# Root bits with nodes on partitions, turns by a matmul, and kept transposed rows in a routed feed-forward and Taylor attention kernel

**Trace summary.** How to read it: one execution, slowest core, us unless ns; L and a number is a source line. 1 busy time by engine, 2 the same in 40 slices (tenths; PEclk the granted TensorE clock), 3 DMA queues, 4 the chain that set the end, 5 groups by cost and what they waited for, 6 DMA issues and landing times.

```text
span 735.8 us, 16151 instructions
## 1 busy us (share of the span) xinstructions
PE 566.6 (77%) x4430; PEld 458.6 (62%) x4431; DVE 426.2 (58%) x1285; ACT 261.0 (35%) x657; POOL 373.4 (51%) x455
## 2 busy tenths in 40 slices
PE   0056769999997779997999998899996672588870
PEld 0055256666766568896889887677784441477760
DVE  5756696777774336664566665366776631266650
ACT  0011235655563124443444444354442130222210
POOL 5623487777770430018771200577651677077773
PEclk9985579999999989999999999799998775699985
DMA  7998915544540484459765543212200632554410
GB/s 225 337 284 269 282 47 141 125 120 124 154 99 1 70 307 131 134 138 299 224 179 143 150 128 115 86 53 80 71 18 1 242 136 106 138 149 130 133 33 0
DMA packets 126765, 103.07 MB, mean 140 GB/s; under 512 B 10213, under 2 KB 115842, under 8 KB 125936
## 3 DMA queue, kind: packets, MB, share of 16 engines
q10 hardware_dynamic: 58480, 37.39, 18.1%
q1 hardware_dynamic: 54608, 35.00, 16.8%
q0 software_dynamic: 13648, 30.32, 13.2%
HBM read 49.82 MB, written 48.58 MB: 134 GB/s over the span
## 4 chain that ended last, share of the span: by engine, by line
PE 47%; DVE 15%; issue 11%; DMA 10%; POOL 8%; ACT 4%; ACTq 1%; DVEq 1%; SPq 0%; POOLq 0%
PE psum L1333 8%; PE psum L1366 7%; POOL out L522 5%; DVE arena L310 4%; DMA rows<-slots 4%; PE psum L1222 4%; POOL slots_f L515 3%; PE psum L1315 3%; DMA stage<-token_rows 3%; PE psum L1415 3%; PE psum L1348 3%; PE psum L1231 2%; PE psum L1332 2%; PE psum L1205 2%; DVE path L601 2%
## 5 line engine op out<-in xcount | busy, mean ns | idle before, releaser
L455 POOL DMA_INDIRECT slots<-token_rows,dest x96 | 106.0, 1105 | 36.9 <-issue 29.0
L1333 PE MATMUL psum<-arena,leaf_place 128*128 x504 | 116.6, 316 | 0.4
L1366 PE MATMUL psum<-arena,leaf_place 128*128 x504 | 116.8, 316 | 0.0
L459 POOL DMA_INDIRECT sort_then_gather<-sorted_out,dest x64 | 60.5, 945 | 84.4 <-DMA sorted_out<-leaf_place 54.5
L1315 PE MATMUL psum<-eye,rows 128*128 128x128 f32 x252 | 70.3, 285 | 31.4 <-DMA rows<-slots_f 19.9
L1366 PEld LDWEIGHTS psum<-arena,leaf_place 128*128 128x128 f32 x504 | 80.0, 200 | 4.7
L1333 PEld LDWEIGHTS psum<-arena,leaf_place 128*128 128x128 f32 x504 | 79.8, 198 | 4.8
L522 POOL DMA_INDIRECT out<-leaf_place,arena x63 | 61.9, 983 | 36.1 <-DVE leaf_place L762 18.1
L310 DVE TENSOR_TENSOR arena<-arena 128x480 f32<-128x480 f32 (+14 forms) x210 | 72.4, 423 | 11.1 <-ACT arena L940 10.8
L742 DVE TENSOR_SCALAR low<-psum 128x21 bf16<-128x21 f32 x84 | 15.5, 185 | 96.3 <-PE psum L1333 96.1
L1348 PE MATMUL psum<-eye,leaf_place 128*128 128x128 f32 x252 | 70.2, 282 | 0.0
(11 more groups left out here) (200 smaller groups left out, 1234.9 us busy)
## 6 DMA issues: line engine op xcount, KB each, us to landing
rows<-slots SPq DMA_DIRECT2D x63, 192.0 KB
sorted_out<-leaf_place ACTq DMA_DIRECT2D x63, 192.0 KB
slots_f<-unused_row ACTq DMA_DIRECT2D x6, 1349.2 KB, 9.8
slots<-unused_row ACTq DMA_DIRECT2D x8, 1008.0 KB
arena<-in_w POOLq DMA_DIRECT2D x16, 272.0 KB, 5.7
arena<-in_w POOLq DMA_DIRECT2D x16, 256.0 KB, 5.7
arena<-slots_f SPq DMA_DIRECT2D x21, 193.5 KB
slots<-unused_row ACTq DMA_DIRECT2D x1, 4032.0 KB
```

Source lines behind the costliest of these rows:

```text
L455: pool.indirect_dma_start(slots[r], bass.IndirectOffsetOnAxis(ap=dest[:, t, r:r + 1], axis=0), xn_all[:, t, :], None).then_inc(scattered[r ...
L459: pool.indirect_dma_start(to, None, sorted_out[r], bass.IndirectOffsetOnAxis(ap=at[:, tile, r % QKV:r % QKV + 1], axis=0)).then_inc(done, 16)
L1333: last = T.matmul(to, rowsT[b][:, t * P:(t + 1) * P], w1_v[:, bass.ds(g * COLS, COLS)], start=False, stop=True)
L1366: last = T.matmul(to, hidT[b][:, t * P:(t + 1) * P], w2_v[:, bass.ds(g * D, D)], start=False, stop=True)
```

**Timings so far.**

- median of three executions: 737.22 us (734.47 to 739.44)
- profiled execution, its own time: 737.45 us
- its span in the trace: 735.8 us
- PE busy: 566.6 us, 77%
- DVE busy: 426.2 us, 58%
- POOL busy: 373.4 us, 51%
- ACT busy: 261.0 us, 35%

**Computes.**

```python
xn = layernorm(x)
out = x + taylor_attention(xn) + ffn(xn)

# taylor_attention: 8 heads of 16, q and k expanded to 1, x, x*x products; no softmax
kv_state = einsum('bhnd,bhne->bhde', k, v)
out = einsum('bhnd,bhde->bhne', q, kv_state) / maximum(den, EPS)

# ffn: four binary trees (q, k, v, f), depth 8: 255 nodes, 256 leaves of width 16
node = 0
for _ in range(8):
    logit = einsum('bsd,bsd->bs', xn, nw[node]) + nb[node]
    node = 2 * node + 1 + (logit > 0)
leaf = node - 255
h = act(xn @ w1[leaf] + b1[leaf])
y = h @ w2[leaf] + b2[leaf]
# q, k, v from three trees; y = xn + softmax(q k^T) v; the fourth tree on y
```

**Change tried.** The logits of a batch are now computed with the 96 root nodes on the partitions and the 512 tokens along the row: one comparison per batch with a threshold per partition (`limit`) gives 0 or 1 per node and token. A matmul with a constant table (`turns`: 1 for a turn to the right on the way to a group, -1 for a turn to the left, and 1 minus the number of right turns in the row of a node whose bit is always 1) gives 1 for the group that a token is in and 0 or less for the others; a Relu makes it the one-hot row. TensorE reads the normalised rows without a staging copy. The transposed rows of all batches are kept (seven in the place of the first tree's second weights, which are now loaded late), and the Taylor stage reads them. The biases are loaded on ScalarE's queue at the start, and the loads of their parts for the first tree come after the counting. The slots are cleared by three transfers from a tile of 672 zeros, issued by SyncE once the input has arrived. Some constants are set by VectorE instead of GpSimd.

```diff
@@ sync
-            sp.dma_start(bias_rest, bias).then_inc(s["bias_in"], 16)
+            sp.dma_start(limit[:, :], nbroot.rearrange("o n -> n o")[0:NODES, :]).then_inc(s["root_in"], 16)
+            sp.dma_start(turns_raw[:, :], turns).then_inc(s["root_in"], 16)
...
-            with sp.Fori(0, BATCH // 2) as it:
-                for b in range(2):
-                    sp.wait_ge(s["xn_ready"], it * 2 + b + 1)
-                    sp.wait_ge(two["r_tr"][b], it)
-                    sp.dma_start(stage[b][:, :, :], xn_all[:, bass.ds((it * 2 + b) * TPB, TPB), :]).then_inc(
-                        two["r_staged"][b], 16)
-
-            sp.wait_ge(two["r_tr"][0], BATCH // 2)
-            with sp.Fori(0, EARLY) as it:
-                sp.wait_ge(s["t_tr"], it)
-                sp.dma_start(stage[0][:, :, :], xn_all[:, bass.ds(it * TPB, TPB), :]).then_inc(s["t_staged"], 16)
-            sp.dma_start(xn_late[:, :, :], xn_all[:, EARLY * TPB:BATCH * TPB, :]).then_inc(s["late_staged"], 16)
+            sp.wait_ge(two["x_in"][1], 16)
+            sp.wait_ge(s["zeros_made"], 1)
+            for r in range(QKV):
+                clear_slots(sp, r)
+            w1_v, w2_v, _, _ = weights(0)
+            sp.dma_start(w1_v, w1[0], max_dma_last_dim=8192).then_inc(w_in[0], 16)
+            sp.wait_ge(s["t_q"], EARLY)
+            sp.dma_start(w2_v, w2[0], max_dma_last_dim=8192).then_inc(w_in[0], 16)
+    def clear_slots(eng, r):
+        eng.dma_start(slots[r].rearrange("(p k) d -> p (k d)", p=P).rearrange("p (n c) -> p n c", c=ZERO_COLS),
+                      zeros.unsqueeze(1).broadcast_to([P, SLOT_TILES * D // ZERO_COLS, ZERO_COLS])).then_inc(s["zeroed"], 16)
@@ gpsimd
-            pool.wait_ge(s["bias_stored"], 16 * PARTS)
-            load_biases(pool, 0)
 
             count.update(base=count["n"], per=TPB, n=0)
             with pool.Fori(0, BATCH) as it:
...
-            pool.wait_ge(s["zeroed"], 16 * (1 + (QKV - 1) * BATCH // 2))
+            pool.wait_ge(s["bias_stored"], 16 * PARTS)
+            load_biases(pool, 0)
+            pool.wait_ge(s["zeroed"], 16 * QKV)
@@ vector
+            def root_bits(n):
+                b, turn = of_batch(0, n)
+                dve.wait_ge(two["r_logit"][b], turn + 1)
+                if n >= 2:
+                    dve.wait_ge(s["r_score"], n - 1)
+                V.tensor_scalar(right[b][:, :], bank(2 + b)[0:NODES, :], limit[:, :], None, ALU.is_gt).then_inc(
+                    two["r_bits"][b], 1)
+
+            LEAD = 4
+            for n in range(LEAD):
+                normalise(n)
+            dve.wait_ge(s["turns_ready"], 1)
+            for n in range(BATCH):
+                root_bits(n)
+                if n + LEAD < BATCH:
+                    normalise(n + LEAD)
...
-            with dve.Fori(0, BATCH // 2) as it:
-                count["turn"] = it
-                for b in range(2):
-                    dve.wait_ge(two["r_logit"][b], it + 1)
-                    route(step, bank(2 + b, TPB * QKV * GROUPS), 0, QKV, it * 2 + b, (two["r_bits"][b], it + 1), onehot, s["onehot"])
@@ scalar
-            act.wait_ge(s["unused_ready"], 1)
-            act.wait_ge(s["attn_w_in"], 48)
-            act.dma_start(slots[0].rearrange("(p k) d -> p k d", p=P),
-                          unused_row[:, 0:D].unsqueeze(1).broadcast_to([P, SLOT_TILES, D])).then_inc(s["zeroed"], 16)
+            act.dma_start(bias_rest, bias).then_inc(s["bias_in"], 16)
...
-            pieces = BATCH // 2
-            with act.Fori(0, pieces) as it:
-                for r in range(1, QKV):
-                    act.dma_start(slots[r].rearrange("(a p k) d -> a p k d", a=pieces, p=ZERO_PARTS)[bass.ds(it, 1)].rearrange(
-                        "a p k d -> p (a k) d"), unused_row[0:ZERO_PARTS, 0:D].unsqueeze(1).broadcast_to(
-                            [ZERO_PARTS, SLOTS // pieces // ZERO_PARTS, D])).then_inc(s["zeroed"], 16)
-                for b in range(2):
-                    act.wait_ge(two["r_tr"][b], it + 1)
-                    act.wait_ge(two["r_logit"][b], it)
-                    A.copy(stageT[b][:, :], bank(b)).then_inc(two["r_xT"][b], 1)
+            def root_rows_back(n):
+                b, turn = of_batch(0, n)
+                act.wait_ge(two["r_tr"][b], turn + 1)
+                A.copy(xT[n], bank(b)).then_inc(two["r_xT"][b], 1)
+
+            def groups_hot(n):
+                act.wait_ge(s["r_score"], n + 1)
+                A.activation(onehot[:, n * TPB:(n + 1) * TPB, :], bank(4 + n % 2, TPB * NODES).rearrange(
+                    "p (t g) -> p t g", g=NODES), ACT.Relu).then_inc(s["onehot"], 1)
...
             def rows_back(i):
-                act.wait_ge(s["t_tr"], i + 1)
-                act.wait_ge(s["t_q"], i)
-                A.copy(stageT[0][:, :], bank(0)).then_inc(s["t_xT"], 1)
@@ tensor
-            def root_rows_t(it, k):
+            def root_rows_t(n):
...
-                    last = T.transpose(bank(b)[:, t * P:(t + 1) * P], stage[b][:, t, :], eye[:, :])
+                    last = T.transpose(bank(b)[:, t * P:(t + 1) * P], xn_all[:, n * TPB + t, :], eye[:, :])
...
-                logits(stageT[b], bank(2 + b, TPB * QKV * GROUPS), 0, QKV, two["r_logit"][b])
+                T.matmul(bank(2 + b)[0:NODES, :], wroot_sb[:, 0:NODES], xT[n], start=True, stop=True).then_inc(
+                    two["r_logit"][b], 1)
...
+            def root_scores(n):
...
+                for t in range(TPB):
+                    last = T.matmul(bank(4 + b)[:, t * NODES:(t + 1) * NODES], right[b][:, t * P:(t + 1) * P], turns_bf[:, :],
+                                    start=True, stop=True)
+                last.then_inc(s["r_score"], 1)
...
             def taylor(i, first=False, last=False):
 
-                if not last:
-                    rows_t(i + 1)
...
-            with pe.Fori(0, EARLY - 2) as it:
-                taylor(it + 1)
+            for i in range(1, EARLY - 1):
+                taylor(i)
```

More of the change, by code:

```diff
@@ L42 @@
 SLOTS = SLOT_TILES * P
-ZERO_PARTS = 126
+ZERO_COLS = 672
 PIECES_F, ZERO_PARTS_F = 6, 112
@@ L67, with build @@
 assert all((h * FEAT) // P == h and ((h + 1) * FEAT - 1) // P == h + 1 for h in range(PACK))
-def build(nc, x, w1, w2, bias, wroot, nbroot, wqkv, gamma, wout, out):
+def build(nc, x, w1, w2, bias, wroot, nbroot, turns, wqkv, gamma, wout, out):
     def sb(name, shape, dt=FP32):
@@ L105, in build @@
     stage = [sb(f"stage_{b}", [P, TPB, D]) for b in range(2)]
-    stageT = [sb(f"stageT_{b}", [P, SEQ]) for b in range(2)]
-    bits = sb("bits", [P, TPB * QKV, TOPN, 2], BF16)
-    path = [sb(f"path_{l}", [P, TPB * QKV, 2 ** l], BF16) for l in range(1, TOP)]
+    xT_late = sb("xT_late", [P, SEQ])
+    feat_0 = sb("feat_0", [P, SEQ])
+    bits = sb("bits", [P, TPB, TOPN, 2], BF16)
+    path = [sb(f"path_{l}", [P, TPB, 2 ** l], BF16) for l in range(1, TOP)]
+    NODES = QKV * GROUPS
+    right = [sb(f"right_{b}", [NODES, SEQ], BF16) for b in range(2)]
+    turns_raw = sb("turns_raw", [NODES, NODES])
+    turns_bf = sb("turns_bf", [NODES, NODES], BF16)
+    limit = sb("limit", [NODES, 1])
     oh_cols, pre_cols = TILES * QKV * GROUPS // 2, (TILES + 1) * QKV * GROUPS // 2
@@ L163, in build @@
     qfeat = cut(TPB * HEADS * FEAT).rearrange("p (t h f) -> p t h f", t=TPB, h=HEADS)
-    featT = [[stageT[1][:, :], stage[1][:, :, :].rearrange("p t d -> p (t d)")] if half == 0 else [] for half in range(2)]
+    featT = [[feat_0[:, :], stage[1][:, :, :].rearrange("p t d -> p (t d)")] if half == 0 else [] for half in range(2)]
     for half in range(2):
         featT[half] += [cut(SEQ, min(P, HFEAT - c * P)) for c in range(len(featT[half]), CHUNKS)]
+    zeros = cut(ZERO_COLS)
+    xT = [weights(0)[1][:, n * SEQ:(n + 1) * SEQ] for n in range(EARLY)] + [xT_late[:, :]]
     assert cut_at[0] <= W_COLS + TILES * D
@@ L174, in build @@
     feat_weight = cut(FEAT)
-    xn_late = sb("xn_late", [P, TPB, D])
     batch_scale = sb("batch_scale", [P, TPB])
@@ L237, in build @@
         "count_ready_f", "pad_ready_f", "gcol_ready_f", "grow_ready_f", "group_ready_f", "dest_ready_f", "prefixed_f",
-        "t_staged", "late_staged", "t_tr", "t_xT", "t_scale", "t_kv", "t_kv_out", "t_ksquares", "t_kfeat", "t_q", "t_q_out",
+        "r_score", "t_scale", "t_kv", "t_kv_out", "t_ksquares", "t_kfeat", "t_q", "t_q_out",
         "t_qsquares", "t_qfeat",
@@ L243, in build @@
         "a_ykeep", "a_ytr", "a_yT",
-        "a_logit", "a_bits", "a_z", "zeroed_f", "unused_ready", "ones_again")}
+        "a_logit", "a_bits", "a_z", "zeroed_f", "zeros_made", "unused_ready", "turns_ready", "ones_again")}
     two = {n: [sem(f"{n}_{b}") for b in range(2)] for n in (
-        "x_in", "r_staged", "r_tr", "r_xT", "r_logit", "r_bits", "rank", "picked", "rank_f", "picked_f",
+        "x_in", "r_tr", "r_xT", "r_logit", "r_bits", "rank", "picked", "rank_f", "picked_f",
         "rows_in", "rows_tr", "rowsT", "hid_ready", "hid_masked", "hid_tr", "hidT", "leafT", "res_ready",
@@ L421, in _ @@
```

(124 more changed lines are left out.)

**Forecast.** The prediction took staging transfers to pace the root stage from 24.8 us, and GpSimd's counting after the change. Savings of 18 (loop) + 5 (statistics) + 1 (Taylor stage) = 24 us gave 737 - 24 = 713 us, range 703 to 723.

**Effect.** The kernel now needs 3.2% less time.

| | before | after |
|---|---|---|
| median | 735.97 us (4 runs) | 712.44 us (4 runs, 711.46 to 714.21) |
| ratio, 95% interval | | 0.9677 [0.9634, 0.9719] |
| profiled execution, its time | 737.45 us | 711.46 us |
| its span | 735.8 us | 709.8 us |
| statistics end (`stat_attn_scale`, L567 before, L577 after) | 24.6 us | 20.7 us |

The account below looks back on a forecast made before the run.

Parts of the forecast that it names:

- staging sets the pace, so with it gone the counting does (18 us): Root stage loop: without the 7 us staging transfer per batch, GpSimd's counting paces it; 33 us where 51 us stood.
- The counting as the new pace: Root stage: GpSimd's four dependent additions take 3.0 us per batch, 24 us for eight, after 6.4 and about 3 us.
- The statistics (5 us): Before the loop: biases split before the statistics start save 6.4 us of drawn-out operations, less 1.5 us for input: 5 us.
- The Taylor stage (1 us): Taylor stage: one transposition per batch (0.66 us) and a copy leave, but VectorE's products carry the chain; 1 us in all.
- The way to the other side: Root stage: clearing 12 MB in one burst delays root weights and turns; loop starts near 55 us, total 744 us.

**Why the total came out right and the wait named for it was one of three.**

**The main cause.** The root stage got shorter by 23.1 us of the 26.0 us between the spans, and three waits that stood one behind the other went together: for the staging transfers, for ScalarE while it issued the clearing, and for VectorE's routing. From the end of the statistics to the end of the counting (the loop) the kernel before took 51.3 us. Without its staging transfers it took 43.1 us; with the new clearing and the other parts too, but the old routing on VectorE, 36.1 us; with everything 32.1 us. Another 3.9 us came from statistics that end earlier.

**The step that failed: staging sets the pace, so with it gone the counting does (18 us).** The loop did shrink by 19.2 us, to 32.1 us where 33 us was forecast. But with the staging transfers alone removed from the kernel before, it shrank by 8.2 us only, in a trace that was the fastest of nine executions; the median time fell by 4.7 us. Behind that wait stood another: ScalarE issued the clearing transfers between its copies and was held while it did, up to 10.6 us at a time. With the old clearing put back alone, the finished kernel's loop went from 32.1 to 44.1 us and its time from 712.4 to 724.2 us. So with the old clearing and no staging the loop takes 43 to 44 us, with the old routing or the new. The forecast saw the clearing only as traffic, that slows the staging or holds back the root weights, not as time of the engine that issues it. The trace of before had it. From 24.7 to 76 us its chain of waits (the work that ended last, followed back) is staging for 42.8% and ScalarE's issue (ACTq) for 17.6%, with these two rows:

```profile
55.46 5.00 ACTq L897
...
60.55 3.96 ACTq L897
```

And from 20 to 66 us ScalarE's copies waited 22.1 us for TensorE and 15.6 us for its own issue. That the sum came within 1 us of the measured time is in part luck: the same edit took away the wait that the forecast had not priced. Not measured are the kernel before with the clearing alone moved, and the finished kernel with the staging alone put back.

**The counting as the new pace** held: the first count starts 9.0 us after the statistics end (9.4 us forecast), and from there eight batches take 23.1 us, 2.88 us each. The forecast's 3.0 us was read from a batch before which GpSimd had still waited 0.73 us for VectorE; at the new pace this gap is 0.62 us. The table of turns is needed for it: with the old routing a batch took 3.73 us while VectorE normalised as well, and the loop 4.0 us more.

**The statistics (5 us)** came out as 3.9 us in the trace of the kernel after, and as 4.8 to 5.4 us in four other traces with the biases loaded first, of kernels that differ from it in the clearing or the routing alone. The drawn-out operations went as forecast: from the last `bn_stats` to the end of the statistics it was 10.5 us and is 4.2 us, 6.3 us less. What differs from trace to trace is the input that shares the memory with the biases: its second half was there at 13.3 us instead of 10.9 in the kernel after, 2.4 us later, and 0.9 to 1.6 us later in the other four, where 1.5 us was forecast. Unlike the forecast, the splitting was not over before the statistics start: it ran until 13.06 us, beside the first `bn_stats`, which it did not draw out. With the biases loaded late alone, the statistics ended 4.6 us later and the kernel took 718.6 us. The Trainium skill, in "SBUF — State Buffer", section "SBUF: two separate sides", says that a VectorE operation with two inputs in SBUF and a GpSimd operation that reads SBUF need the same pair of ports, and whichever starts first has it for its whole instruction. The trace agrees: a subtraction that takes 0.20 us alone took 2.41 us beside a GpSimd operation of 2.38 us.

**The Taylor stage (1 us)** gave nothing. TensorE lost its four transpositions per batch, but a batch takes 20.26 us, as before (20.25 and 20.31 us). In the kernel before they and their copy were not on the chain of waits: in one batch they started at 138.40 and 139.17 us, while the chain ran through VectorE's products:

```profile
137.91 1.77 DVE arena L310 x4
```

**The way to the other side**, that one burst of clearing holds back the root weights, did not come about: the root weights were issued at 6.05 us and landed 5.7 us later, before the clearing began at 13.32 us, and the first transposition waited for the normalised rows, at 22.48 us, and not for a load.

**What to carry to other kernels.**

The largest wait in a chain need not be the whole pace; before pricing its removal, read the smaller rows of the chain in the same stretch, and look at what each engine of the loop waits for besides, and at what it is held by. An engine that computes in a loop should issue transfers there only if it can spare the time: bulk work belongs on a queue whose engine has nothing in the loop, or at least in long pieces. When several waits lie one behind the other, changing one part at a time prices each of them, and the prices don't add up: 8.2 us for the staging (taken from the kernel before), 12.0 us for the clearing and 4.0 us for the routing (each put back into the kernel after) make 24.2 us, more than the 19.2 us that the loop lost.

**What the runs showed of the hardware.**

Issuing is not always short. With the old clearing put back into the kernel after, two clearing transfers of 1,008 KB took ScalarE 12.31 us to issue in 512-byte pieces, and 3.61 us at the same place in pieces of 2,688 bytes (over 126 and 128 partitions; the two were not separated). The length of the pieces is not all of it: with the old clearing the transfer ahead of the two, 4,032 KB in 512-byte pieces, took 0.68 us to issue at 13.48 us, with none of the clearing ahead of it; and SyncE, with long pieces, spent 12.60 of its 16.23 us on the third transfer. So the issue took long behind other clearing transfers of the same queue. The Trainium skill, in "DMA: Bandwidth & Descriptors", section "Issuing engines are not separate DMA queues", says that starting transfers from several engines saves only the time that the sequencer takes to start them, "which is usually small relative to the DMA itself". Here that time was not small: on SyncE's queue the same short pieces took 25.04 us to issue and left the time at 712.8 us, on ScalarE's queue, between its copies, it was 724.2 us.

VectorE's `bn_stats` wasn't drawn out beside GpSimd: sixteen of them took 3.19 us while GpSimd subtracted for 2.38 us beside them, and the next sixteen 3.19 us when the splitting was over.
